# Attention and a routed expert layer on one core: the first expert weight kept in its own order, the second loaded in 1 KB rows

## The diff under test

W1 keeps its own order: cast and subtraction now read and write 1024 elements one after the other, and the matmuls take hidden units 128h to 128h + 127 for step h. W2 has to match, so partition q now holds the hidden units q, 128 + q, 256 + q and so on, and its load turns from one row of 8 KB into eight rows of 1 KB per partition. b1 would then have to be loaded number by number; instead it is turned into columns once, during the attention block. SP loads b1 as 64 rows of 128, TensorE transposes it (a new entry `bT` of the plan), VectorE copies it out of PSUM, and SP stores it to DRAM as `b1_columns`, from where each tile loads 8 numbers per partition as before. GpSimd clears the tile `b1_rows` first.

```diff
-    late = [("Wi", 0), ("wT", 2), ("G", 0)]
+    late = [("Wi", 0), ("wT", 2), ("G", 0), ("bT", 0)]
...
+                sp.wait_ge(consts, 9)
+                sp.dma_start(b1_rows[0:E * HC, :], b1.rearrange("e (c q) -> (e c) q", q=P)).then_inc(b1_in, 16)
...
+                    elif it[0] == "bT":
+                        sp.wait_ge(misc_done, job[it] + 1)
+                        sp.dma_start(b1d.rearrange("e q c -> q e c"),
+                                     b1_cols[:].rearrange("q (e c) -> q e c", e=E)).then_inc(b1_stored, 16)
...
-                sp.dma_start(w2r0, W2[0].rearrange("(p c) n -> p c n", c=HC)).then_inc(in_w2[0], 16)
+                sp.dma_start(w2r0, W2[0].rearrange("(c p) n -> p c n", p=P)).then_inc(in_w2[0], 16)
...
+                    elif kind == "bT":
+                        pe.wait_ge(b1_in, 16)
+                        ps = bank(it)
+                        pe.transpose(ps[:, 0:P], b1_rows[:], ident[:]).then_inc(misc_full, 1)
...
+                    elif kind == "bT":
+                        dve.wait_ge(misc_full, job[it] + 1)
+                        dve.tensor_copy(b1_cols[:], ps_m[job[it] % 2][:, 0:E * HC]).then_inc(misc_done, 1)
...
-            w1 = [[sb(f"w1{p}{k}", [P, DC, HC, P], F32R) for k in "hl"] for p in range(2)]
+            w1 = [[sb(f"w1{p}{k}", [P, DC, F], F32R) for k in "hl"] for p in range(2)]
...
-                    sp.dma_start(w2r[p], W2[bass.ds(e, 1), :, :].rearrange("a (q c) n -> q (a c) n", c=HC))\
+                    sp.dma_start(w2r[p], W2[bass.ds(e, 1), :, :].rearrange("a (c q) n -> q (a c) n", q=P))\
...
-                    sp.dma_start(b1s[p][:], b1[bass.ds(e, 1), :].rearrange("a (q c) -> q (a c)", c=HC))\
+                    sp.dma_start(b1s[p][:], b1d[bass.ds(e, 1), :, :].rearrange("a q c -> q (a c)"))\
...
-                    nc.scalar.copy(w1[p][0][:, c].rearrange("q h m -> q m h"),
-                                   w1r[p][:, c, :].rearrange("q (m h) -> q m h", h=HC)).then_inc(w1_hi, 1)
+                    nc.scalar.copy(w1[p][0][:, c, :], w1r[p][:, c, :]).then_inc(w1_hi, 1)
...
-                                last = mm3(pe, ps_h[q % 2][:, k * TS:(k + 1) * TS], [w[:, c, h, :] for w in w1[p]],
+                                last = mm3(pe, ps_h[q % 2][:, k * TS:(k + 1) * TS], [w[:, c, h * P:(h + 1) * P] for w in w1[p]],
...
-                    dve.tensor_tensor(w1[p][1][:, c].rearrange("q h m -> q m h"),
-                                      w1r[p][:, c, :].rearrange("q (m h) -> q m h", h=HC),
-                                      f32(w1[p][0][:, c]).rearrange("q h m -> q m h"),
-                                      ALU.subtract).then_inc(w1_lo, 1)
+                    dve.tensor_tensor(w1[p][1][:, c, :], w1r[p][:, c, :], f32(w1[p][0][:, c, :]),
+                                      ALU.subtract).then_inc(w1_lo, 1)
```

More of the change, by code:

```diff
@@ L177, in build_kernel @@
     x2d = nc.dram_tensor("x_after_attention", [S, D], F32).ap()
+    b1d = nc.dram_tensor("b1_columns", [E, P, HC], F32).ap()
     plan = make_plan(NT)
@@ L182, in build_kernel @@
         chunk0.append(chunk0[-1] + i // 4 + 1)
-    KINDS = ("wT", "M", "G", "xT", "qm", "v", "fT", "t", "pre")
+    KINDS = ("wT", "M", "G", "bT", "xT", "qm", "v", "fT", "t", "pre")
     HILO = ("M", "xT", "qm", "v", "fT")
@@ L268, in build_kernel @@
             pad = sb("pad", [P, ROW], F32)
+            b1_rows = sb("b1_rows", [P, P], F32)
+            b1_cols = sb("b1_cols", [P, E * HC], F32)
             causal = sb("causal", [P, CH], F32)
@@ L356, in build_kernel @@
             padded = sem("padded")
+            b1_in = sem("b1_in")
+            b1_stored = sem("b1_stored")
             block = ctx.enter_context(nc.Block())
@@ L423, in _ @@
                 sp.wait_ge(padded, 16 * (E + 1))
+                sp.wait_ge(b1_stored, 16)
             @block.gpsimd
@@ L452, in _ @@
                 pool.iota(tau_i[:], pattern=[[1, NTILES]], base=0, channel_multiplier=0).then_inc(consts, 1)
+                pool.memset(b1_rows[:], 0.0)
                 link(pool.memset(pad[:], 0.0))
@@ L1011, in _ @@
                 sp.dma_start(xr[0][:], xs[0:TS, :].rearrange("(a q) d -> q a d", q=P)).then_inc(in_x[0], 16)
-                sp.dma_start(b1s[0][:], b1[0].rearrange("(q c) -> q c", c=HC)).then_inc(in_b[0], 16)
+                sp.dma_start(b1s[0][:], b1d[0]).then_inc(in_b[0], 16)
                 sp.dma_start(b2s[0][:], rows_bcast(b2[0], P)).then_inc(in_b[0], 16)
```

## The program it belongs to

```python
logits = t @ W_gate + b_gate
probs = jax.nn.softmax(logits, axis=-1)
topv, topi = jax.lax.top_k(probs, 2)
...
mid = jax.nn.relu(jnp.einsum('nd,edh->neh', t, W1) + b1)     # W1: [8, 256, 1024], b1: [8, 1024]
eout = jnp.einsum('neh,ehd->ned', mid, W2) + b2              # W2: [8, 1024, 256]
moe_out = jnp.einsum('ne,ned->nd', route, eout)
out = moe_out.reshape(B, S, -1) @ W_out + b_out
```

## Baseline

| | |
|---|---|
| device time, median of 3 runs | 1175.13 us (1174.59 to 1175.27) |
| profiled execution, span from the first to the last instruction | 1177.5 us |
| mean granted TensorE clock of that execution | 0.983 of full speed |
| TensorE busy | 1079.2 us (92%) |
| VectorE busy | 917.7 us (78%) |
| ScalarE busy | 615.8 us (52%) |
| GpSimd busy | 243.6 us (21%) |
| data moved by DMA | 153.32 MB |

### Its profile

One profiled execution on the slowest core, in us unless ns is written; L12 is line 12 of the kernel. 1 busy time (PEld: TensorE's weight loads), 2 busy tenths in 40 slices (PEclk: granted clock), 3 DMA queues, 4 the chain that ended last, 5 costly groups with the idle time before them and its releaser, 6 DMA issues. The chain is left out here.

```text
span 1177.5 us, 23286 instructions
## 1 busy us (share of the span) xinstructions
PE 1079.2 (92%) x8070; PEld 1018.1 (86%) x8070; DVE 917.7 (78%) x2228; ACT 615.8 (52%) x1218; POOL 243.6 (21%) x264
## 2 busy tenths in 40 slices
PE   8999999999999999996499999999999999999958
PEld 7899999999999999986488888888888888888948
DVE  6887877777777766666388888888888888888658
ACT  3444444343444434442277766677766677766424
POOL 1011101111111110112113222233222233222270
PEclk9999999999999999998699999999999999999979
DMA  3211111111111100016655556555565555556556
GB/s 95 81 55 55 60 50 41 51 55 45 40 39 37 41 28 28 28 41 151 171 188 195 192 218 222 189 190 190 200 223 216 189 186 195 193 217 221 164 200 229
DMA packets 81282, 153.32 MB, mean 130 GB/s; under 512 B 13884, under 2 KB 58046, under 8 KB 76224
## 3 DMA queue, kind: packets, MB, share of 16 engines
q1 hardware_dynamic: 74400, 135.65, 34.4%
q0 software_dynamic: 6816, 16.83, 4.0%
HBM read 123.81 MB, written 30.45 MB: 131 GB/s over the span
## 5 line engine op out<-in xcount | busy, mean ns | idle before, releaser
L1069 ACT ACTIVATE mid<-ps_h,b1s 128x256 f32<-128x256 f32 x312 | 127.4, 492 | 166.0 <-PE ps_h L41 166.0
L1034 POOL DMA_INDIRECT expert_rows<-esb,eidx x78 | 76.5, 980 | 395.5 <-DVE esb L1186 373.7
L520 ACT ACTIVATE scores<-scores,negm 128x512 f32<-128x512 f32 (+2 forms) x144 | 98.8, 687 | 79.8 <-DVE negm L794 79.8
L788 DVE CUSTOM_DVE_ANT_0 scores<-ps_s,causal 128x512 f32<-128x512 f32 (+2 forms) x144 | 92.9, 645 | 37.9 <-PE ps_s L41 27.1
L473 POOL DMA_INDIRECT routed_rows<-trow,slot x64 | 63.0, 984 | 239.8 <-DVE slot L872 211.8
L1174 DVE TENSOR_TENSOR midTl<-mid,midTh 128x512 fp32r<-128x512 f32 x156 | 108.0, 692 | 5.4
L1152 DVE TENSOR_TENSOR w10l<-scores,w10h 128x1024 fp32r<-128x1024 f32 x40 | 80.9, 2025 | 31.5 <-ACT w10h L1049 31.5
L39 PE MATMUL ps_h<-xrTh,w10h 128*128 128x256 f32 x320 | 92.6, 289 | 13.6 <-ACT mid L1069 12.2
L39 PE MATMUL ps_e<-w20h,midTh 128*128 128x256 f32 x320 | 93.9, 294 | 9.4 <-DVE midTl L1174 9.4
L39 PE MATMUL ps_h<-xrTh,w11h 128*128 128x256 f32 x304 | 88.0, 289 | 12.0 <-ACT mid L1069 12.0
L39 PE MATMUL ps_e<-w21h,midTh 128*128 128x256 f32 x304 | 89.5, 294 | 9.2 <-DVE midTl L1174 9.2
(11 more groups left out here) (236 smaller groups left out, 3748.1 us busy)
## 6 DMA issues: line engine op xcount, KB each, us to landing
scores<-in_L_ffn_W_dram SPq DMA_DIRECT2D x40, 1024.0 KB, 6.8
w1r<-in_L_ffn_W_dram SPq DMA_DIRECT2D x19, 1024.0 KB, 5.1
w2r<-in_L_ffn_W_dram SPq DMA_DIRECT2D x19, 1024.0 KB, 7.1
xr<-routed_rows SPq DMA_DIRECT2D x39, 257.0 KB, 2.8
yt<-expert_rows SPq DMA_DIRECT2D x16, 512.0 KB, 6.0
b2s<-in_L_ffn_b_dram SPq DMA_DIRECT2D x39, 128.0 KB, 3.0
xn<-in_L_attn_x_dram SPq DMA_DIRECT2D x16, 256.0 KB, 2.9
xres<-in_L_attn_x_dram SPq DMA_DIRECT2D x32, 128.0 KB, 2.7
```

The costliest lines, as they stand in the source:

```text
L520: nc.scalar.activation(p, p, ACT.Exp, bias=negm[:, i:i + 1], scale=SCALE, accum_out=lsum[:, i, c:c + 1]).then_inc(exp_done, 1)
L788: dve.tensor_tensor_reduce(scores[:, g % NS, 0:w], ps_s[g % 2][:, 0:w], mask, 1.0, NEG, ALU.add, ALU.max, mxs[:, i, c:c + 1]).then_inc(sco ...
L1034: pool.indirect_dma_start(yk, bass.IndirectOffsetOnAxis(ap=eidx[p][:, s:s + 1], axis=0), esb[p][:, s, :], None, bounds_check=K2 * S - 1, o ...
L1069: r = nc.scalar.activation(mid[:, h, :], ps_h[q % 2][:, k * TS:(k + 1) * TS], ACT.Relu, bias=b1s[p][:, h:h + 1])
```

## On the chip

Run time went down by 5.2%.

The changed kernel takes 1113.9 us (median of 4 runs, 1113.56 to 1114.45), the kernel before 1175.2 us (4 runs, 1174.59 to 1175.55). The ratio is 0.9478, with a 95% interval of 0.9464 to 0.9491. The forecast was 1113 us, in a range of 1107 to 1126. The profiled execution of the changed kernel took 1114.45 us, and its span is 1112.4 us; every execution on record that has both takes 1.8 to 2.2 us longer than its span.

What follows compares the result with a forecast made beforehand. TensorE was taken as the bound, with idle time to recover only in the expert stretch. Profiled 1177.5 - 62 + 0.3 = 1115.8 us, less 2.4 us to the median, gave 1113.4, rounded 1113; range 1107 to 1126 us.

Steps and rivals of the forecast that it cites:

- Term 1: Expert tiles: in-order W1 cast and subtraction end TensorE's waits for relu and `midTl`, 1.63 us a tile, 62 us.
- Term 2: Expert tiles: W2 in rows of 1 KB lands about 0.6 us later, off the path, 0 us.
- Nothing else moved: Expert tiles: assumption that only the period shrinks, to 11.95 us, cutting W1's room by 1.63 to 6.9 us.
- Rival D: Expert tiles: W1 comes late because the chain from `esb` keeps its length; 19 us, 1132 us; chance 0.05.
- Term 3: Attention block: turning b1 into columns once costs 0.3 us, between 0 and 3 us.
- Term 4: Start of the expert stage: first W1 cast shortens, but TensorE's warm-up and the transposes behind it hide that; gain 0.
- A: W1 cast: only part of its 2.06 us is due to the stride; 20 us lost, 1133 us; chance 0.07.
- B: W1 cast: 1024 elements cost 2.06 us in any order, so the time stays 1175 us; chance 0.03.
- C: Expert tiles: W2's 1 KB rows make DMA the bound, 1195 us at 120 GB/s; chance 0.04, half of it slower.

Runs made afterwards that it cites:

- two kernels with one half each: The changed kernel with only the W1 subtraction back on its 512-byte stride, 1149.04 us, or only the W1 cast, 1148.81 us.

## Afterwards

### Why the prediction came out

**Term 1, the two stalls: right, in mechanism and size.** The forecast was 62 us; the tiles give 62.43. Its steps, one by one: the cast holds ScalarE 0.96 (measured 0.94); the relu of quarter 1 ends at 4.15 (4.16); `midTl` of quarter 2 ends at 8.27 (8.31); the tile takes 11.95 (11.97). The subtraction, taken at 1.20 as an upper bound, takes 1.216, so that bound was 0.02 too low, with no effect, since VectorE had 0.8 us to spare. The two kernels with one half each show that the cast made the first stall and the subtraction the second.

**Term 2, W2 in rows of 1 KB: right.** Nothing on the path, and W2 lands 0.2 to 0.6 us later than with rows of 8 KB (7.4 to 7.8 us against 7.2), where 0.6 was forecast. What was off is the room that W1 has. I worked it out as 6.9 us from its issue to its use. It is 8.35 us, from the issue to the start of the cast:

```profile
685.10 0.38 SPq L1017 DMA_DIRECT2D scores<-in_L_ffn_W_dram  x1
```

```profile
693.45 1.05 ACT L1069 CAST w10h<-scores 128x1024 fp32r<-128x1024 f32 x1
```

"Nothing else moved" was the failed step, and it failed to the good side by 1.44 us. Of these, 0.62 come from `esb` itself, which ends 1.07 us after the start of its tile where it ended at 1.69, because VectorE gets to it earlier; I had named that cause and then left it out of the sum. The other 0.82 come from the way from `esb` to the issue: the issue waits for GpSimd's `eidx` cast, and that shortened too (last section). Rival D had less behind it than I gave it.

**Term 3, b1: right within what can be measured.** 0.3 us forecast; without the b1 work the time is the same.

**Term 4, the start of the stage: right at 0.** `xrTh` still waits for the transposes behind the warm-up, now 4.18 us where it was 2.38: what the faster W1 cast gave back there turned into a longer wait. Cutting the warm-up gave it back to the lower clock.

**The conversion from span to median: wrongly reasoned, without effect on the number.** I forecast a span of 1115.8 and took 2.4 us off for the median, because the span of the profiled execution lay that much above the median of the runs. That is no constant of the kernel: an execution takes 1.8 to 2.2 us longer than its own span, so the profiled one before, with its 1177.5, took about 1179.5 us (an estimate) and was a late one. The late time went into the sum with 1177.5 and out of it again with the 2.4: what I forecast is the median before less the saving, 1175.1 - 62 + 0.3. The span came out 3.4 us lower than forecast, because there the late time stayed in: 2.9 of it (with the 0.3 for b1) lie ahead of the first tile and 0.4 in the tiles. So the number to hold against the forecast saving of 61.7 us is that between the medians, 61.3, and its interval is about 1.6 us to either side. Agreement within that is what the working supports; agreement to half a microsecond is luck.

**The rivals.** A (the cast stays dear) and B (the stride is not the cause) are excluded by the casts' durations and by the two half-undone kernels. C (W2 makes DMA the bound) is excluded at 1 KB and even at 256 bytes. D is excluded by W1's landing, 5.1 us in the middle and 7.2 at the most, against a room of 8.35; with the room of 6.9 that I had worked out, the latest landings would have been late.

```profile
w1r<-in_L_ffn_W_dram SPq DMA_DIRECT2D x19, 1024.0 KB, 5.1
```

In the experiments four of my numbers missed: 0.84 us a tile instead of 1.0 for the subtraction alone, 1190 us instead of about 1175 for the stepped reads, 1341 instead of about 1300 for the stepped weight loads, and 1211 instead of about 1176 for the steps of 32 and 128 bytes. The first has not been followed further. The shorter warm-up was to give up to 2.8 us and gave nothing.

### What to carry to other kernels

When an engine waits a little in every tile for another that has idle time itself, look in order of time for one long instruction that stands ahead of the awaited one; here 1.0 us less in each cast and 0.8 less in each subtraction gave back both stalls, and no more, since TensorE is then full. Look at the access pattern of such an instruction before its size: reordering during a cast or a subtraction about doubled its price at every step tried from 16 bytes on, on whichever side the step stood, and moving the step into the weight loads was worse still; put it into DMA rows, where 1 KB or even 256 bytes were hidden. And make a forecast against the median of the runs by differences between stretches of the profile, not by one execution's total.

### What was not expected of the hardware

**The price of a step is a threshold between 8 and 16 bytes.** For 1024 fp32 elements a partition, in order or 8 bytes apart: cast 1.05 and 1.17 us, subtraction 1.22 and 1.22. At 16 bytes: 2.16 and 2.07. At 32, 128 and 512 bytes: casts of about 2.1 to 2.4, subtractions of about 2.0 to 2.6. It comes once, whether input, output or both are stepped. The page "SBUF — State Buffer" of the Trainium skill (section Door 1: The DMA port swizzle) says that memory lines are 16 bytes long and that full bandwidth needs at least two hits in a line; the runs agree, since 8 bytes give two fp32 elements a line and 16 bytes give one.

**A shorter instruction on VectorE shortened one on GpSimd.** The cast `eidx` reads 2 elements a partition. Before and after, by its durations (least, median, most, in ns):

```profile
L1030 POOL CAST eidx<-xr x39: 375/1727/2064, 581.5 to 1107.3; 128x2 uint32<-128x2 f32 x39
```

```profile
L1050 POOL CAST eidx<-xr x39: 274/934/948, 578.6 to 1041.7; 128x2 uint32<-128x2 f32 x39
```

It runs beside a W1 subtraction and ends with it. In the kernel before, GpSimd and VectorE in order of time:

```profile
699.67 1.73 POOL L1030 CAST eidx<-xr 128x2 uint32<-128x2 f32 x1
```

```profile
699.35 2.01 DVE L1152 TENSOR_TENSOR w11l<-w1r,w11h 128x1024 fp32r<-128x1024 f32 x1 [0.75 <-ACT w11h L1049]
```

The cast ends at 701.40 and the subtraction at 701.36; after, the subtraction that starts at 682.96 ends at 684.17 and the cast beside it, from 683.28, at 684.21. SP issues W1 behind that cast: from the end of `esb` to the issue it was 5.72 us (696.58 to 702.30) and is 4.90 (680.20 to 685.10), which is how W1 got 0.8 us of its room. The same page of the Trainium skill (section Who interferes with whom) says that a VectorE instruction with two SBUF inputs holds up a GpSimd instruction that reads SBUF; the subtraction has two such inputs, and the ends of these instructions agree. The experiments vary it. With the subtraction alone on its stride, and with steps of 8 and 16 bytes, `eidx` falls beside a `midTl` of 0.69 us and takes 0.26 and 0.27 us (medians), though there are subtractions of over 2 us in each tile; with the cast alone on its stride it starts 0.04 us behind a subtraction of 1.22 and takes 1.23. In all three it ends 0.04 us after the instruction beside it. So it is not the size of the cast that counts but where it falls.

**Stepped weight loads.** A 128x128 load with 32 bytes between elements takes 338 ns instead of 191, and the matmuls behind it then come every 0.24 us instead of 0.12: with steps in W1 alone, the kernel is 14% slower than before.
